# A two-layer transformer block on eight cores: causal masks added by four 64x64 matmul tiles, all expert weights spread by DMA, ScalarE's function table loaded at the start, and the first weights loaded in two pieces

## The chip, the cores and the metric

The kernel runs on all 8 NeuronCores of one Trainium2 chip. Each core takes 2 of the 16 batches of 256 tokens and works alone; nothing is exchanged. The metric is the device time in microseconds (us) of the slowest core. Engines are PE (TensorE, matmul), DVE (VectorE), ACT (ScalarE), POOL (GpSimd) and SP (SyncE, which only issues DMAs here).

## The reference

Two layers, each with attention and a feed-forward part that read the same normalized input and are added to `x`:

```
xn = _layernorm(x)
x = x + attn0(xn) + ffn0(xn)      # 16 heads of 16; ffn0: weights are lut[idx], silu(gate) * up, 688 wide
xn = _layernorm(x)
x = x + attn1(xn) + ffn1(xn)      # attn1 with rotary embedding; ffn1: 8 experts of 176, top 2 by softmax, and a shared one of 352
attn = jnp.where(causal, attn, -jnp.inf); probs = softmax(attn)
y = jnp.einsum('enc,ne->nc', eo, comb)      # comb: token x expert weights, zero but for the top 2
```

## The kernel before

Work is written as steps `KIND:r:j`. `r` is 0 and 1 for the core's two batches in layer 0, and 2 and 3 for the same batches in layer 1; `j` is a head pair (0 to 7) or a feed-forward tile of 128 rows. The table `ORDERS` gives each engine its own list of steps by hand, and each engine goes through its list strictly in order; semaphores join them. So a step that has to wait holds up all that stands behind it on its engine.

Products are made to nearly full precision from a high and a low part: helper `three` (L563) issues three 256-column fp32r matmuls (L565, L566, L567) for each product, and each operand is split into `HI` (a cast on ACT, L766) and `LO` (a subtraction on DVE or POOL).

Layer 0's feed-forward weights come from indices. For each of four chunks ACT computes eight `VALUE` steps (L776: an affine function of the lowest bit that gives one of two table entries) and DVE picks among them with seven `SELECT` steps (L879) by the other bits, which `BIT` steps (L871) extract. `DIFF` (L864) computes the differences of table entries that every `VALUE` needs. `WHI` (ACT) and `WLO` (POOL) then split the chunk.

Attention, by head pair: `MAX` (L627, four matmuls on the row halves 0 to 47 and 64 to 111 of the array, two each) gives the scores, `MXM` (L636) adds the causal mask to the two diagonal blocks of each half by a bf16 product of an identity and a mask of 128x128, and DVE reduces the maximum (L983, L984). `NM` transposes the maxima, SP copies them into the stack `stk`. `ST` (L655) makes the transposed scores with the maxima subtracted; in layer 0 `STM` (L664) adds the mask to them the same way, in layer 1 POOL masks the exponentials instead. ACT takes the exponentials; `PV` (L681, L684, column tiles of 32) multiplies with the values. The scores, transposes, projections and router steps share two PSUM pairs, `paira` and `pairb`, in turn.

`STK:r:j` is SP's copy of the split queries and keys of two head pairs into `stk`: six DMAs each. In layer 1 the router gives `comb`. `CT` (L606) transposes it; its high part goes to `combT`, its low part too, and to a row buffer that `KEEP` (L547) writes to DRAM. `SPREAD` (L554) reads it back to all 128 partitions for the first 8 expert tiles. The remaining 48 rows of each expert are packed one after another into 3 more tiles; for these `CB` (L616) makes the weights by three matmuls with an owner matrix `esel`, loaded by POOL, and ACT copies them to `combB` (L817). POOL multiplies hidden tiles by `combB` (L1089).

`WARM` steps are eight products of zeros each. `G` is gate and up of a feed-forward tile (12 matmuls), `D` its down projection (6), `H` the split of the hidden tile.

Of the kernel before, what the change touches and what calls it, by code (L numbers as in the profile page):

```python
# [80 lines left out]
PIECES = [("qkv0", "act", "dve"), ("wo0", "act", "dve"), ("qkv1", "act", "dve"),  # L81
# [13 lines left out]
UNIT_KINDS = ("X", "NM", "QK", "TR", "V", "VR", "OT", "CT", "CB", "MAX", "ST", "PROJ")  # L95
# [13 lines left out]
        LOAD:qkv0 LOAD:wo0 STK:0:0 STK:0:1 STK:0:2 STK:0:3 NM:0:0 NM:0:1 STK:1:0 STK:1:1 STK:1:2 STK:1:3 LOAD:qkv1  # L109
        NM:1:0 LOAD:dn1_0 NM:1:1 LOAD:gu1_0 LOAD:gu1_1 LOAD:dn1_1 LOAD:gu1_2 LOAD:gu1_5 LOAD:gu1_4 LOAD:dn1_3  # L110
        LOAD:gu1_3 LOAD:wo1 LOAD:dn1_5 LOAD:dn1_2 LOAD:dn1_6 LOAD:dn1_4 LOAD:gu1_6 STK:2:0 KEEP:2 STK:2:1 SPREAD:2
        STK:2:2 STK:2:3 NM:2:0 NM:2:1 STK:3:0 STK:3:1 STK:3:2 STK:3:3 NM:3:0 KEEP:3 SPREAD:3 NM:3:1 OUT:2 OUT:3
    """,
    "pe": """
        X:0 WARM:10 WARM:5 WARM:8 WARM:6 QK:0 X:1 WARM:7 V:0 WARM:4 WARM:11 MAX:0:0 MAX:0:1 MXM:0:0 WARM:0 MXM:0:1
        MAX:0:2 MXM:0:2 MAX:0:3 MXM:0:3 MAX:0:4 WARM:13 G:0:0 MXM:0:4 MAX:0:5 MXM:0:5 WARM:2 MAX:0:6 MXM:0:6 MAX:0:7
        MXM:0:7 NM:0:0 QK:1 NM:0:1 G:0:1 ST:0:0 ST:0:1 STM:0:0 STM:0:1 ST:0:2 STM:0:2 ST:0:3 STM:0:3 PV:0:0 ST:0:4
        STM:0:4 ST:0:5 STM:0:5 PV:0:1 ST:0:6 STM:0:6 MAX:1:0 MXM:1:0 PV:0:2 MAX:1:1 ST:0:7 STM:0:7 MXM:1:1 G:0:2
        MAX:1:2 MAX:1:3 MXM:1:2 MXM:1:3 G:0:3 D:0:0 MAX:1:4 MAX:1:5 MXM:1:4 G:1:0 D:0:1 MXM:1:5 NM:1:0 PV:0:3
        MAX:1:6 MAX:1:7 MXM:1:6 MXM:1:7 D:0:2 G:1:1 V:1 G:1:2 D:0:3 ST:1:0 ST:1:1 STM:1:0 STM:1:1 G:1:3 TR:0 NM:1:1  # L120
        PV:1:0 OT:0 D:1:0 D:1:1 ST:1:2 ST:1:3 STM:1:2 STM:1:3 G:0:4 G:0:5 ST:1:4 ST:1:5 STM:1:4 D:1:2 STM:1:5 PV:1:1
        ST:1:6 ST:1:7 STM:1:6 PV:1:2 STM:1:7 D:1:3 PROJ:0 D:0:4 D:0:5 PV:1:3 TR:1 G:1:4 OT:1 G:1:5 X:2 PROJ:1 QK:2
        G:2:0 WARM:3 D:1:4 D:1:5 G:2:1 VR:2 G:2:2 G:2:3 CT:2 D:2:0 X:3 D:2:1 G:2:4 G:2:5 MAX:2:0 MXM:2:0 MAX:2:1
        MXM:2:1 D:2:2 MAX:2:2 MXM:2:2 MAX:2:3 MXM:2:3 G:2:6 NM:2:0 QK:3 MAX:2:4 MXM:2:4 D:2:3 G:2:7 G:2:8 ST:2:0
        D:2:4 ST:2:1 MAX:2:5 MXM:2:5 D:2:5 MAX:2:6 MAX:2:7 MXM:2:6 MXM:2:7 G:2:9 D:2:6 CB:2 NM:2:1 PV:2:0 ST:2:2
        ST:2:3 G:2:10 G:2:11 ST:2:4 ST:2:5 PV:2:1 D:2:7 D:2:8 D:2:9 ST:2:6 MAX:3:0 MXM:3:0 G:2:12 ST:2:7 MAX:3:1
        MXM:3:1 PV:2:2 MAX:3:2 MAX:3:3 MXM:3:2 MXM:3:3 G:2:13 D:2:10 NM:3:0 PV:2:3 MAX:3:4 MAX:3:5 MXM:3:4 MXM:3:5
        D:2:11 G:3:0 TR:2 VR:3 G:3:1 ST:3:0 ST:3:1 G:3:2 D:2:12 MAX:3:6 CT:3 MXM:3:6 G:3:3 D:2:13 MAX:3:7 CB:3
        MXM:3:7 G:3:4 ST:3:2 ST:3:3 PV:3:0 NM:3:1 D:3:0 D:3:1 G:3:5 G:3:6 D:3:2 ST:3:4 ST:3:5 PV:3:1 D:3:3 D:3:4
# [21 lines left out]
        LNS:0 DIFF BIT:0:0 BIT:0:1 BIT:0:2 LNN:0 SELECT:0:0 X:0 LO:qkv0 BIT:0:3 BIT:1:0 SELECT:0:1 LNS:1 SELECT:0:2  # L151
        SELECT:0:3 SELECT:0:4 QK:0 SELECT:0:5 SELECT:0:6 LNN:1 BIT:1:1 BIT:1:2 SELECT:1:0 BIT:1:3 SELECT:1:1 X:1
        BIT:2:0 SELECT:1:2 SELECT:1:3 SELECT:1:4 MAX:0:0 MAX:0:1 MAX:0:2 SELECT:1:5 MAX:0:3 SELECT:1:6 MAX:0:4
        MAX:0:5 MAX:0:6 MAX:0:7 BIT:2:1 SELECT:2:0 SELECT:2:1 SELECT:2:2 QK:1 BIT:2:2 SELECT:2:3 SELECT:2:4 BIT:2:3
        BIT:3:0 SELECT:2:5 SELECT:2:6 BIT:3:1 BIT:3:2 G:0:0 MAX:1:0 G:0:1 BIT:3:3 MAX:1:1 SELECT:3:0 MAX:1:2 MAX:1:3
# [1015 lines left out]
```

## Time and profile before

| | us |
|---|---|
| median of 3 runs | 221.24 (220.41 to 221.31) |
| the profiled execution | 220.72 |
| its span on the slowest core (core 7) | 219.0 |
| spans of the eight cores | 216.5 to 219.0 |
| busy: PE, DVE, ACT, POOL | 190.7, 162.3, 131.6, 96.7 |

The span runs from the first to the last instruction; the time has about 1.7 us more around it. PE's busy time counts each matmul to its modelled end, so neighbours overlap in it and a full PE is not a PE at its peak.

### The profile page before, as it was taken

What the parts mean: (1) busy time and instruction counts of PE and PEld (TensorE: products, weight loads), DVE (VectorE), ACT (ScalarE), POOL (GpSimd) and SP (SyncE); (2) the same over time, 40 slices, a digit from 0 to 9 for tenths busy, and PEclk for the clock granted to TensorE, in tenths of its full rate; (3) what the DMA queues carried; (4) which work ended last, traced back from release to release, by engine and by line L of the source; (5) the groups of instructions that cost most, each with busy time, mean ns of one, the idle gap of its engine ahead of it and who ended that gap; (6) DMA issues with size and microseconds to landing.
All of it is one profiled execution on the core that took longest, in us unless ns stands there. A gap on an engine that the chain in (4) does not pass through costs nothing.

```text
span 219.0 us, 4589 instructions; the slowest of 8 cores (216.5 to 219.0 us)
## 1 busy us (share of the span) xinstructions
PE 190.7 (87%) x1706; PEld 163.3 (75%) x1706; DVE 162.3 (74%) x314; ACT 131.6 (60%) x224; POOL 96.7 (44%) x97
## 2 busy tenths in 40 slices
PE   0356298998999998998988998989999999999993
PEld 0355296684588987788977967878878988889993
DVE  1389999999699996647599483997696874345772
ACT  0699795987899758764866432437533546364320
POOL 5104004400243447164964995777781133273320
PEclk9988559998899999999999999999999999999999
DMA  3870356103657200697722577001653023000011
GB/s 97 223 250 0 58 97 104 33 4 49 107 89 164 82 18 2 190 250 288 197 91 41 93 201 154 0 1 28 106 101 63 0 72 128 0 0 3 0 48 51
DMA packets 10277, 19.07 MB, mean 87 GB/s; under 512 B 2560, under 2 KB 3984, under 8 KB 10000
## 3 DMA queue, kind: packets, MB, share of 16 engines
q1 hardware_dynamic: 10176, 18.68, 35.6%
q8 instruction: 14, 0.23, 0.4%
q0 software_dynamic: 80, 0.10, 0.2%
q14 instruction: 7, 0.06, 0.1%
HBM read 11.87 MB, written 0.54 MB: 57 GB/s over the span
## 4 chain that ended last, share of the span: by engine, by line
PE 52%; DVE 18%; SPq 3%; issue 3%; DMA 2%; ACT 2%; DVEq 0%
PE gu L565 5%; PE gu L566 5%; PE gu L567 5%; DVE values L879 4%; PE acc L565 4%; PE pv L681 4%; SPq L502 3%; PE acc L567 3%; PE acc L566 3%; PE pairb L655 3%; PE paira L655 2%; DVE mx L984 2%; PE pairb L565 2%; DVE mx L983 2%; DMA stk<-split 2%
## 5 line engine op out<-in xcount | busy, mean ns | idle before, releaser
L879 DVE COPY_PREDICATED values<-bits,values 128x1024 f32<-128x1024 uint16 (+1 forms) x28 | 38.3, 1393 | 3.0 <-ACT values L776 2.5
L565 PE MATMUL gu<-xT,wG 128*128 128x256 f32 x112 | 32.7, 292 | 0.0
L566 PE MATMUL gu<-xT,wG 128*128 128x256 f32 x112 | 31.5, 282 | 0.0
L567 PE MATMUL gu<-xT,wG 128*128 128x256 f32 x112 | 31.5, 281 | 0.0
L846 ACT ACTIVATE th<-gu 128x256 f32<-128x256 f32 (+1 forms) x40 | 15.3, 384 | 24.1 <-PE gu L567 23.9
L1059 POOL TENSOR_TENSOR hs<-hb,hs 128x256 fp32r<-128x256 f32 (+1 forms) x18 | 17.5, 979 | 26.6 <-ACT hs L855 26.5
L1089 POOL TENSOR_TENSOR hb<-hb,combB 128x256 f32<-128x256 f32 x22 | 17.8, 810 | 20.5 <-DVE hb L1022 19.1
L1015 DVE SCALAR_TENSOR_TENSOR th<-th,gu 128x256 f32<-128x256 f32 (+1 forms) x40 | 16.5, 413 | 12.6 <-ACT th L846 12.4
L855 ACT CAST hs<-hb 128x256 fp32r<-128x256 f32 (+1 forms) x40 | 16.0, 404 | 13.2 <-POOL hb L1089 9.0
L565 PEld LDWEIGHTS gu<-xT,wG 128*128 128x128 f32 x112 | 21.1, 188 | 1.0 <-DVE hb L1022 0.5
L566 PEld LDWEIGHTS gu<-xT,wG 128*128 128x128 f32 x112 | 21.2, 189 | 0.0
L567 PEld LDWEIGHTS gu<-xT,wG 128*128 128x128 f32 x112 | 21.1, 188 | 0.0
L776 ACT ACTIVATE values<-bit0b,lut,lutd 128x1024 f32<-128x1024 uint16 (+1 forms) x16 | 20.4, 1331 | 0.0
L776 ACT ACTIVATE values<-bits,lut,lutd 128x1024 f32<-128x1024 uint16 x16 | 18.7, 1233 | 2.6 <-POOL wA L1046 2.5
L1027 DVE TENSOR_TENSOR hs<-hb,hs 128x256 fp32r<-128x256 f32 x22 | 13.6, 625 | 8.5 <-ACT hs L855 8.4
L1046 POOL TENSOR_TENSOR wA<-values,wA 128x1024 fp32r<-128x1024 f32 (+1 forms) x3 | 6.5, 2163 | 28.6 <-ACT wA L781 27.7
L1053 POOL TENSOR_TENSOR wG<-rawG,wG 128x1024 fp32r<-128x1024 f32 x7 | 16.8, 2417 | 4.0 <-ACT wG L766 4.0
L1022 DVE SCALAR_TENSOR_TENSOR hb<-th,gu 128x256 f32<-128x256 f32 (+1 forms) x40 | 16.8, 421 | 2.4 <-POOL hs L1059 1.0
L565 PE MATMUL acc<-wA,hs 128*128 128x256 f32 x56 | 17.0, 303 | 0.3 <-DVE hs L1027 0.3
L828 ACT ACTIVATE prob<-pairb 128x768 f32<-128x768 f32 x17 | 13.8, 812 | 4.6 <-PE pairb L664 2.9
L711 PE MATMUL paira<-ident,xn 128*128 128x128 f32 x12 | 2.8, 379 | 15.2 <-DVE xn L937 15.2
L566 PE MATMUL acc<-wA,hs 128*128 128x256 f32 x56 | 15.6, 279 | 0.0
(199 smaller groups left out, 576.4 us busy)
## 6 DMA issues: line engine op xcount, KB each, us to landing
stk<-split SPq DMA_DIRECT2D x96, 64.0 KB, 2.3
rawG<-w_lin SPq DMA_DIRECT2D x7, 512.0 KB, 9.5
rawA<-w_lin SPq DMA_DIRECT2D x8, 256.0 KB, 4.5
combB<-comb_kept SPq DMA_DIRECT2D x2, 1024.0 KB, 6.2
rawQ<-w_lin SPq DMA_DIRECT2D x1, 776.0 KB, 5.7
idx<-idx SPq DMA_DIRECT2D x3, 256.0 KB, 7.1
rawB<-w_lin SPq DMA_DIRECT2D x1, 768.0 KB, 9.2
xt<-x_in SPq DMA_DIRECT2D x2, 256.0 KB, 5.6
```

What stands on the lines that cost most here:

```text
L565: pe.matmul(out, lhs(0), rhs(0), start=start, stop=False, **more)
L566: pe.matmul(out, lhs(0), rhs(1), start=False, stop=False, **more)
L567: return pe.matmul(out, lhs(1), rhs(0), start=False, stop=stop, **more)
L776: act.activation(value_of(r, j), bit_of(r, 0), ACT.Identity, scale=lutd[:, j:j + 1], bias=lut[:, 2 * j:2 * j + 1]).then_inc(value_done, 1)
L846: act.activation(th[rows, g % 2, :], gu[g % 2][rows, 0, :], ACT.Tanh, scale=0.5).then_inc(tanh_done, 1)
L855: act.copy(hs[rows, g % 3, 0, :], hb[rows, g % 2, :]).then_inc(h_hi, 1)
L879: dve.copy_predicated(value_of(r, kept), bit_of(r, bit), value_of(r, other)).then_inc(select_done, 1)
L1015: dve.scalar_tensor_tensor(th[rows, g % 2, :], th[rows, g % 2, :], 1.0, gu[g % 2][rows, 0, :], ALU.add, ALU.mult)\
L1022: dve.scalar_tensor_tensor(hb[rows, g % 2, :], th[rows, g % 2, :], 0.5, up_of(g, r, j), ALU.mult, ALU.mult).then_inc(hid_done, 1)
L1053: pool.tensor_tensor(piece(r, 1), raw_piece(r), piece(r, 0).bitcast(F32), ALU.subtract)\
L1059: pool.tensor_tensor(hs[rows, g % 3, 1, :], hb[rows, g % 2, :], hs[rows, g % 3, 0, :].bitcast(F32), ALU.subtract).then_inc(h_lo["pool"], 1)
L1089: pool.tensor_tensor(hb[:, g % 2, :], hb[:, g % 2, :], combB[:, j - TS, :], ALU.mult).then_inc(weighted, 1)
```

## The change

1. **Masks.** `MXM` and `STM` issue four matmuls of 64x64 tiles in place of two of 128x128. The identity is 64 wide and stands twice (rows 0 to 63 and 64 to 127), the mask too. The quarter of the block in which nothing is masked is left out, so two of the four take 256 columns and two take 128. Each row half writes its own PSUM bank, each column half its own 64 partitions.
2. **Expert weights.** The 48 remaining rows of each expert are dealt out 16 at a time, so that all three remaining tiles have the same owner pattern (16 rows per expert) and one plane of `combB` serves them. That plane is filled by a second DMA in `SPREAD`. `CB`, `esel` with its load, `combT` and the DVE step `CT` go. POOL waits at the first expert tile until both DMAs have landed.
3. **Function table.** ACT's first instruction is an `Exp` on two columns of constants, ahead of everything that waits for data.
4. **Early weights.** `qkv0` (1536 columns) is loaded and split as `qk0` (1024) and `v0` (512); `QK` waits for the first alone.
5. **Orders.** All five lists are written anew. SP's first loads are steps of its list now, in the same order as before.

```diff
-PIECES = [("qkv0", "act", "dve"), ("wo0", "act", "dve"), ("qkv1", "act", "dve"),
+PIECES = [("qk0", "act", "dve"), ("v0", "act", "dve"), ("wo0", "act", "dve"), ("qkv1", "act", "dve"),
...
-        X:0 WARM:10 WARM:5 WARM:8 WARM:6 QK:0 X:1 WARM:7 V:0 WARM:4 WARM:11 MAX:0:0 MAX:0:1 MXM:0:0 WARM:0 MXM:0:1
+        X:0 WARM:11 WARM:7 WARM:4 QK:0 WARM:0 X:1 WARM:3 V:0 MAX:0:0 MAX:0:1 MXM:0:0 WARM:13 WARM:5 MXM:0:1 MAX:0:2
...
-        VALUE:0:0 VALUE:0:1 X:0 HI:qkv0 VALUE:0:2 VALUE:0:3 VALUE:0:4 VALUE:0:5 VALUE:0:6 VALUE:0:7 QK:0 VALUE:1:0
+        VALUE:0:0 VALUE:0:1 X:0 HI:qk0 HI:v0 VALUE:0:2 VALUE:0:3 VALUE:0:4 VALUE:0:5 VALUE:0:6 VALUE:0:7 QK:0
...
-                    sp.wait_ge(comb_rows_done, r - B + 1)
-                    sp.dma_start(comb_kept[r - B], comb_rows).then_inc(comb_in_dram, 16)
+                    unit_read(sp, ("CT", r, None))
+                    sp.dma_start(comb_kept[r - B], comb_rows[:, :]).then_inc(comb_in_dram, 16)
...
                     sp.dma_start(combB[:, 0:NE, :], comb_kept[r - B].partition_broadcast(P)).then_inc(comb_spread, 16)
+                    sp.dma_start(combB[:, NE, :], comb_kept[r - B].unsqueeze(1).broadcast_to([NE, EPART, S]))\
+                        .then_inc(comb_spread, 16)
...
-                elif kind == "CB":
...
-                    for x, t in enumerate(range(NE, TE)):
-                        mm = pe.matmul(banks(s)[:, x // 2, (x % 2) * S:(x % 2 + 1) * S], esel(t),
-                                       combT[0:40, :], start=True, stop=True)
...
-                    for r2 in range(2):
-                        diag = banks(("MAX", r, j))[:, r2, :].rearrange("p (a c) -> p a c", c=P)[:, 0:4:3, :]
-                        mm = pe.matmul(diag, identb[:, :], maskb[:, 0:1, :].broadcast_to([P, 2, P]), start=False,
-                                       stop=True, skip_group_check=True)
+                    for half in range(2):
+                        for r2 in range(2):
+                            rows = slice(HALF_P * r2, HALF_P * (r2 + 1))
+                            diag = banks(("MAX", r, j))[HALF_P * half:HALF_P * (half + 1), r2, :]\
+                                .rearrange("p (a c) -> p a c", c=P)[:, 0:4:3, HALF_P * half:]
+                            mm = pe.matmul(diag, eyeb[rows, :], maskb[rows, 0, 0:HALF_P * (2 - half)].unsqueeze(1)
+                                           .broadcast_to([HALF_P, 2, HALF_P * (2 - half)]), start=False, stop=True,
+                                           skip_group_check=True)
...
+            act.wait_ge(neg_half_set, 1)
+            act.activation(rsum[:, :], negh[:, :], ACT.Exp)
...
-                        pool.wait_ge(comb_spread, 16 * (r - B + 1))
-                    elif j == TS + NE:
-                        unit_read(pool, ("CB", r, None))
-                    pool.tensor_tensor(hb[:, g % 2, :], hb[:, g % 2, :], combB[:, j - TS, :], ALU.mult).then_inc(weighted, 1)
+                        pool.wait_ge(comb_spread, 32 * (r - B + 1))
+                    pool.tensor_tensor(hb[:, g % 2, :], hb[:, g % 2, :], combB[:, min(j - TS, NE), :], ALU.mult).then_inc(weighted, 1)
```

DVE's start before (`lutd` is `DIFF`, `bits` are `BIT`, `xn` the normalized input, `values` a `SELECT`, `xT` and `wB` the low parts):

```order
L864 TENSOR_TENSOR lutd<-lut 128x8
L871 TENSOR_SCALAR bits<-idx 128x1024 x3
L937 TENSOR_SCALAR xn<-xt,mv,rstd 128x256 x2
L879 COPY_PREDICATED values<-bits,values 128x1024
L942 TENSOR_TENSOR xT<-paira,xT 128x512
L887 TENSOR_TENSOR wB<-rawB,wB 128x1536
```

And DVE's start now:

```order
L859 TENSOR_SCALAR bits<-idx 128x1024
L852 TENSOR_TENSOR lutd<-lut 128x8
L859 TENSOR_SCALAR bits<-idx 128x1024
L925 TENSOR_SCALAR xn<-xt,mv,rstd 128x256 x2
L859 TENSOR_SCALAR bits<-idx 128x1024 x2
L867 COPY_PREDICATED values<-bits,values 128x1024
L930 TENSOR_TENSOR xT<-paira,xT 128x512
L875 TENSOR_TENSOR wB<-rawB,wB 128x1024
L875 TENSOR_TENSOR wB<-rawB,wB 128x512
```

The first `BIT` stands ahead of `DIFF`, `xn` two `BIT` steps earlier, and the low part is made in two pieces.

SP's queue before, where layer 1's stack and expert weights are sent (`stk` rows are `STK:2:0` to `STK:2:3`):

```order
L502 DMA stk<-split 16x2x512 x6
L547 DMA comb_kept<-comb_raw 8x256
L502 DMA stk<-split 16x2x512 x6
L554 DMA combB<-comb_kept 128x2048
L502 DMA stk<-split 16x2x512 x12
```

And the same place now:

```order
L482 DMA stk<-split 16x2x512 x6
L539 DMA comb_kept<-comb_rows 8x256
L482 DMA stk<-split 16x2x512 x6
L546 DMA combB<-comb_kept 128x2048
L547 DMA combB<-comb_kept 128x1x256
L482 DMA stk<-split 16x2x512 x12
L505 DMA rawA<-w_lin 128x512
```

One more DMA stands between the second and third `STK` step, and the load of `dn1_4` has moved behind the fourth. `CT:2` on PE, which `KEEP:2` waits for, stood behind `G:2:3` and now stands behind `G:2:3 D:2:0 D:2:1`.

PE before, at the first transposed scores of batch 0 (`stk` is `ST`, `maskb` is `STM`):

```order
L655 MATMUL pairb<-stk 128x256 x4
L655 MATMUL paira<-stk 128x256 x4
L664 MATMUL pairb<-maskb,identb 128x256 x2
L664 MATMUL paira<-maskb,identb 128x256 x2
L655 MATMUL pairb<-stk 128x256 x4
```

And now:

```order
L643 MATMUL pairb<-stk 128x256 x4
L643 MATMUL paira<-stk 128x256 x4
L655 MATMUL pairb<-maskb,eyeb 64x2x64 x2
L655 MATMUL pairb<-maskb,eyeb 64x256 x2
L655 MATMUL paira<-maskb,eyeb 64x2x64 x2
L655 MATMUL paira<-maskb,eyeb 64x256 x2
L643 MATMUL pairb<-stk 128x256 x4
```

The order of the steps is the same here; each mask is four instructions instead of two. In the whole list there are 48 mask steps (32 `MXM`, 16 `STM`) before and now.

## Rows read from the trace of the kernel before

**Rows 1.** Head of the page.

```profile
span 219.0 us, 4589 instructions; the slowest of 8 cores (216.5 to 219.0 us)
```

**Rows 2.** Busy us of each engine (PE, PEld, DVE, ACT, POOL), clock, DMA, by stretch.

```profile
12.00:44.00 32.00, 22.04 (x168) 18.22 (x165) 31.49 (x47) 27.42 (x26) 7.38 (x4) 0.79 0.39 82
44.00:84.00 40.00, 38.38 (x357) 30.03 (x358) 37.51 (x55) 32.19 (x49) 12.03 (x9) 0.96 0.35 70
84.00:117.00 33.00, 31.11 (x287) 27.50 (x288) 22.10 (x45) 23.18 (x42) 20.30 (x18) 1.00 0.56 169
117.00:136.00 19.00, 17.09 (x134) 14.25 (x134) 11.44 (x40) 7.90 (x20) 14.65 (x12) 1.00 0.66 139
136.00:216.00 80.00, 78.95 (x745) 70.25 (x744) 55.86 (x123) 36.70 (x85) 38.41 (x46) 1.00 0.17 38
```

**Rows 3.** Timeline of the first 14 us: start, duration, instruction, idle before.

```profile
7.04 0.17 DVE L864 TENSOR_TENSOR lutd<-lut 128x8 f32<-128x8 f32 x1 [1.49 <-DMA lut<-lut_in]
...
7.62 1.28 ACT L776 ACT_TABLE_LOAD   x1 [7.62 <-DVE bits L871]
...
8.92 2.37 ACT L776 ACTIVATE values<-bits,lut,lutd 128x1024 f32<-128x1024 uint16 x2
...
11.32 1.32 DVE L879 COPY_PREDICATED values<-bits,values 128x1024 f32<-128x1024 uint16 x1 [2.47 <-ACT values L776]
11.94 1.47 ACT L766 CAST wB<-rawB 128x1536 fp32r<-128x1536 f32 x1 [0.18 <-DMA rawB<-w_lin]
...
13.32 6.91 ACT L776 ACTIVATE values<-bits,lut,lutd 128x1024 f32<-128x1024 uint16 x6
13.45 1.76 DVE L887 TENSOR_TENSOR wB<-rawB,wB 128x1536 fp32r<-128x1536 f32 x1 [0.23 <-ACT wB L766]
...
15.35 0.55 PE L565 MATMUL pairb<-xT,wB 128*128 128x256 f32 x1 [2.27 <-DVE wB L887]
```

**Rows 4.** Timeline of DVE, 57 to 60 us.

```profile
59.15 0.43 DVE L983 TENSOR_REDUCE mx<-paira 128x2 f32<-128x256 f32 x1 [1.57 <-PE paira L636]
```

**Rows 5.** Timeline of PE, 59.4 to 61.3 us: start and duration of groups.

```profile
59.49 0.40 PE L684 MATMUL pv<-prob,vaug 128*32 128x128 f32 x8
59.83 0.50 PE L627 MATMUL pairb<-stk 48*128 48x256 f32 x4
...
60.66 0.39 PE L664 MATMUL paira<-maskb,identb 128*128 128x256 bf16 x2
60.89 0.38 PE L636 MATMUL pairb<-maskb,identb 128*128 128x256 bf16 x2
```

**Rows 6.** Timeline of PE, 141.7 to 142.6 us.

```profile
141.73 0.40 PE L627 MATMUL paira<-stk 48*128 48x256 f32 x4
142.06 0.39 PE L636 MATMUL paira<-maskb,identb 128*128 128x256 bf16 x2
142.21 0.36 PE L565 MATMUL acc<-wA,hs 128*128 128x256 f32 x1
```

**Rows 7.** Timeline of PE, 173.0 to 173.9 us.

```profile
173.14 0.40 PE L655 MATMUL pairb<-stk 49*128 49x256 f32 x4
173.47 0.38 PE L565 MATMUL gu<-xT,wG 128*128 128x256 f32 x1
```

**Rows 8.** Timeline of SP's DMA issues, 117 to 136 us.

```profile
121.06 0.59 SPq L547 DMA_DIRECT2D comb_kept<-comb_raw  x1
...
125.55 0.52 SPq L554 DMA_DIRECT2D combB<-comb_kept  x1
```

**Rows 9.** Timeline of PE, two waits between 119 and 136 us.

```profile
119.67 0.60 PE L606 MATMUL pairb<-ident,comb 128*40 128x128 f32 x4 [0.90 <-DVE comb L973]
...
135.51 0.51 PE L627 MATMUL pairb<-stk 48*128 48x256 f32 x4 [0.76 <-DMA stk<-split]
```

**Rows 10.** Timeline of PE around the first `CB`.

```profile
147.30 0.28 PE L567 MATMUL acc<-wA,hs 128*128 128x256 f32 x1
147.51 0.61 PE L616 MATMUL pairb<-combT,wB 40*128 40x256 f32 x3
```

More of the change, by code:

```diff
@@ L108 @@
     "sp": """
[L109 to L112, printed above, removed]
+        XL:0 IDX:0 LUT IDENT LOAD:qk0 LOAD:v0 LOAD:wo0 IDX:1 MASKS XL:1 IDX:2 IDX:3 ROPE STK:0:0 STK:0:1 STK:0:2
@@ L113 @@
+        STK:0:3 LOAD:qkv1 NM:0:0 NM:0:1 STK:1:0 STK:1:1 STK:1:2 STK:1:3 NM:1:0 NM:1:1 LOAD:gu1_0 LOAD:dn1_0
+        LOAD:dn1_1 LOAD:gu1_2 LOAD:gu1_1 LOAD:gu1_5 LOAD:gu1_6 LOAD:gu1_4 LOAD:wo1 LOAD:gu1_3 LOAD:dn1_5 LOAD:dn1_2
+        LOAD:dn1_3 LOAD:dn1_6 STK:2:0 KEEP:2 STK:2:1 SPREAD:2 STK:2:2 STK:2:3 LOAD:dn1_4 NM:2:0 NM:2:1 STK:3:0
+        STK:3:1 STK:3:2 STK:3:3 NM:3:0 KEEP:3 SPREAD:3 NM:3:1 OUT:2 OUT:3
     """,
     "pe": """
-        X:0 WARM:10 WARM:5 WARM:8 WARM:6 QK:0 X:1 WARM:7 V:0 WARM:4 WARM:11 MAX:0:0 MAX:0:1 MXM:0:0 WARM:0 MXM:0:1
@@ L120 @@
[L120 to L129, printed above, removed]
@@ L150 @@
     "dve": """
[L151 to L155, printed above, removed]
@@ L161 @@
-        H:2:11 G:2:13 MAX:3:4 H:2:12 H:2:13 MAX:3:5 TR:2 G:3:0 LT:3 G:3:1 MAX:3:6 CT:3 G:3:2 MAX:3:7 G:3:3 YF:2
-        G:3:4 H:3:3 H:3:4 G:3:5 G:3:6 H:3:5 H:3:6 G:3:7 OT:2 G:3:8 H:3:7 G:3:9 H:3:8 TR:3 G:3:10 H:3:9 G:3:11 H:3:10
-        OT:3 YA:2 H:3:11 G:3:12 G:3:13 YA:3 H:3:12 H:3:13 YF:3
+        LNS:0 BIT:0:0 DIFF BIT:0:1 LNN:0 BIT:0:2 BIT:0:3 SELECT:0:0 X:0 LO:qk0 LO:v0 BIT:1:0 SELECT:0:1 LNS:1
+        SELECT:0:2 SELECT:0:3 SELECT:0:4 QK:0 SELECT:0:5 SELECT:0:6 LNN:1 BIT:1:1 BIT:1:2 SELECT:1:0 SELECT:1:1
@@ L660, in _ @@
                 elif kind == "STM":
-                    for r2 in range(2):
-                        diag = banks(("ST", r, j))[:, r2, P:3 * P].rearrange("p (a c) -> p a c", c=P)
-                        mm = pe.matmul(diag, identb[:, :], maskb[:, 1:2, :].broadcast_to([P, 2, P]), start=False,
-                                       stop=True, skip_group_check=True)
+                    for half in range(2):
+                        for r2 in range(2):
+                            rows = slice(HALF_P * r2, HALF_P * (r2 + 1))
+                            diag = banks(("ST", r, j))[HALF_P * half:HALF_P * (half + 1), r2, P:3 * P]\
+                                .rearrange("p (a c) -> p a c", c=P)[:, :, 0:HALF_P * (half + 1)]
+                            mm = pe.matmul(diag, eyeb[rows, :], maskb[rows, 1, HALF_P * (1 - half):].unsqueeze(1)
+                                           .broadcast_to([HALF_P, 2, HALF_P * (half + 1)]), start=False, stop=True,
+                                           skip_group_check=True)
                     mm.then_inc(unit_ready, 1)
```

191 lines of the change are left out of this document (92 added, 99 removed).

## The prediction

> **What bounds the kernel now.** I read the page's head first: the slowest core's span is 219.0 us [rows 1], and the profiled time 1.7 us more. Then I cut the span into stretches, because the average hides that two engines take turns. From 12 to 84 us DVE is busy 31.49 of 32 and 37.51 of 40 us [rows 2]: it picks layer 0's weights from the table and reduces the score maxima, and nothing else there is as full. From 84 us on PE is the full engine, 31.11 of 33 us, and 78.95 of 80 us from 136 to 216 [rows 2]. Between them lies a stretch (117 to 136 us) in which PE is busy 17.09 of 19 us and waits in two places [rows 2, 9]. So the change has to be priced in four places: the start, the DVE stretch, the stretch around 117 to 136, and the PE stretch behind it. What it saves on an engine that is not the full one there is worth nothing.
>
> **The start.** ACT loads its function table only when its first input is there, at 7.62 us, and loses 1.28 us; the first two `VALUE` instructions then take 2.37 us, and DVE stands 2.47 us until 11.32 us [rows 3]. With the table loaded while everyone waits for data, and one `BIT` done ahead of `DIFF`, ACT can begin when `DIFF` ends, at 7.04 + 0.17 = 7.21 us, 1.7 us sooner, and the first `SELECT` can run at 9.6 us. But the gain has to pass a second gate. ACT's next `VALUE` instructions stand behind the split of the early weights, which waits for their landing, at 11.94 us [rows 3]. The load in two pieces helps only in part: the first piece has two thirds of the bytes, so it lands sooner, but not before ACT is free at about 9.6 + 0.6 = 10.2 us counts, and not later than 11.94 us; I take 10.8 us. The second piece ends where the whole ended, at 11.94 us, and its cast takes a third of 1.47 us, so the six `VALUE` instructions start at about 12.45 us instead of 13.32 us. They are what DVE's next selections wait for. The start is therefore worth 0.85 us; the bounds are 0 (ACT held by the second piece, which lands up to 0.9 us later) and 1.7 us. The low part of the first piece takes DVE two thirds of 1.76 us, about 1.2 us, so `QK:0` starts near 13 us, not at 15.35 us [rows 3]. PE has time to spare there; this 2.3 us is not added.
>
> **The masks, unit by unit.** One mask step is two matmuls that end 0.22 us after the ones ahead of them when these are a mask step too (61.05 to 61.27 us, start plus duration) [rows 5]. Behind scores, which use half the rows, it is 142.13 to 142.45 us, 0.32 us [rows 6]: 0.10 us more, the price of changing to the full array with bf16 weights. From a mask step to a full-array matmul there is no price: 142.45 to 142.57 us, one pitch of 0.12 us [rows 6]. From scores to a full-array matmul of fp32r it is 173.54 to 173.85 us, 0.31 us, so 0.19 us over the pitch [rows 7]; and from `PV` to scores four matmuls take 59.89 to 60.33 us, 0.44 us for two pitches of 0.12 us, again 0.20 us [rows 5].
>
> Now four 64x64 matmuls. Scores show two row halves running at once into two banks, since four matmuls fit in two pitches [rows 5]; `PV` shows column tiles running at once in one bank, eight matmuls of 128 columns in 0.40 us [rows 5]. No row shows both at once. If it works, a unit lasts one pitch of 0.11 us instead of 0.22 us and saves 0.11 us. If the tiles run one after another the columns are 256 + 256 + 128 + 128, three pitches, 0.33 us. I take the first, as both halves of it are shown. The new price is on the way out: a mask step followed by `G` or `D` now changes the tiling, 0.19 us, where it cost nothing. One followed by scores or `PV` pays what it paid before.
>
> From 136 us on the new list of PE has 12 mask steps, 8 of them followed by `G` or other full-array work, and one that follows such work (0.10 us more): 8 x 0.19 + 0.10 - 12 x 0.11 = +0.3 us. So where PE is full the masks give nothing and cost a little. Between 84 and 136 us are 8 more; PE waits in that stretch and I take 0. In the DVE stretch it is the other way round: from 49.5 to 59 us eight mask steps stand one behind the other with scores and `PV` on the way to the second batch's first maximum, and DVE stands 1.57 us for it, until 59.15 us [rows 4]. Eight steps by 0.11 us, most of them followed by scores or `PV`, less one exit, are 0.7 us; ACT's exponentials also pace this, so I take 0.6 us. The bounds are 0 and 0.9 us; the 1.57 us of idle time caps it.
>
> The Trainium skill, "TensorEngine Tiling (Array Packing)", section "Key Properties", says that a change of tiling mode, not of the tile alone, drains the array. The 0.10, 0.19 and 0.20 us above are the trace's form of this. By that rule the step from half-row tiles to 64x64 tiles drains too, which is what I count; a rival below has it free. The page "TensorE: Matmul & The Clock Gate", Part 3, says that tiles in distinct row and column groups run together, each starting about 4 ns behind the last. By that the unit would last 0.12 us instead of the 0.11 us taken here, which moves the sum by 0.1 us.
>
> **The expert weights.** `CB` costs PE 147.58 to 148.12 us, 0.54 us, the first time [rows 10]; the second stands behind scores in the same tiling, three pitches, 0.35 us. Both go, and both lie where PE is full: -0.9 us. ACT's two copies, DVE's two steps and POOL's DMA go as well; ACT (36.70 of 80 us) and POOL are not full there [rows 2] and this is worth 0. Against it stands one more DMA in `SPREAD`. SP issues `STK:2:0` to `STK:2:3` without a pause, with `KEEP` 0.59 us and `SPREAD` 0.52 us among them [rows 8]; PE waits 0.76 us for the third of these steps, until 135.51 us, and every later matmul is behind that wait [rows 9]. One more issue moves it by 0.55 us with its gap, and its 128 KB, an eighth of `SPREAD`'s megabyte, add a little in the same queue. I take +0.6 us, bounds 0 (PE's queue gets there later anyway) and 1.5 us (`KEEP:2` also waits for a `CT:2` that stands behind two more `D` steps). That these `D` steps fill the 0.90 us wait at 119.67 us [rows 9] gives nothing: what PE gains there it waits for at 135.51 us.
>
> **The sum.** Start -0.85, DVE stretch -0.6, stack and spread +0.6, `CB` -0.9, late masks +0.3: -1.45 us. Against the profiled execution of 220.72 us this is 219.3 us; its time was 0.5 us under the median of the runs, 221.24 us, which gives 219.8 us. I take 219.6 us.
>
> **The rivals.**
>
> *The early gain does not arrive* (219.6 + 1.45 = about 221.0 us, no change to be told). Its place is the third chunk or the SP queue: ACT's `VALUE:2:0` waits for POOL's split of the first chunk, and layer 1 for six DMAs a step. The new load order, with `dn1_4` behind `STK:2:3`, can hold ACT too. For it: PE's two waits between 119 and 136 us show a stretch set by latencies. Against it: DVE's stretch is so full that an earlier start must show at its end.
>
> *The tiles do not run together*, the slower side. Then a unit is 0.33 us instead of 0.11 us. The late masks cost 12 x 0.22 = 2.6 us more, the four `STM` and four `MXM` steps between 84 and 136 us up to 0.9 us, and the 0.6 us of the DVE stretch are lost: 219.6 + 4.1 = 223.7 us. It decides from 0.09 us more per unit on (1.45 us over 16 units). For it: no row has row and column tiles at once. Against it: each kind alone runs so, and the banks are apart by row half as in the scores.
>
> *No price between half-row and 64x64 tiles.* Some 8 late mask steps behind scores then save another 0.10 us each, and about as many in the DVE stretch: 219.6 - 1.3 = 218.3 us.
>
> **How the numbers follow.** My forecast has 0.46, of its own range 218.6 to 220.6 us; the early gain lost 0.24; the tiles apart 0.13; the free change of tiling 0.17. A difference under 0.5%, 1.1 us, cannot be told from none in this kernel, so the line to faster is at 220.1 us. The forecast's mass is 0.36 below it and 0.10 above; the lost gain is 0.19 within the bound, 0.01 faster and 0.04 slower; the free change is faster; the tiles apart are slower. That makes faster 0.54, same 0.29, slower 0.17. The range runs from 217.2 us, the free change with the start's full 1.7 us, to 222.6 us, between the lost gain and the tiles apart.
>
> **What the new profile would show.** ACT's table load within the first 2 us, and the first `SELECT` near 9.6 us. The six `VALUE` instructions from about 12.45 us. `QK:0` near 13 us. Each mask step ending about 0.11 us behind the last, 0.21 us behind scores, and the next `G` or `D` 0.31 us behind it. DVE's wait before `MAX:1:0` shorter by 0.6 us. The PE wait on the stack no shorter than 0.76 us. From `MAX:2:4` to PE's end 0.6 us less. I am wrong if the four tiles end apart, if ACT is held by `v0`'s landing well beyond 12 us, or if a wait over 1 us stands on PE in the stretch from 136 us on. PE's clock is a further unsure term: it was granted 0.96 from 44 to 84 us [rows 2], and a low piece moved to another place moves the time by up to 1 us.

## The result

| | us, median of 4 | ratio to before, 95% interval |
|---|---|---|
| before | 221.28 (220.41 to 222.38) | |
| changed | 223.99 (223.17 to 224.76) | 1.0109 [1.0077, 1.0141] |

The changed kernel is slower by 1.1%; the medians are 2.7 us apart. That is outside the range on record, and on the side that had 0.17. Ratios, here and below, leave out executions in which a whole die ran disturbed and those over 1.5% above the fastest of their kernel; medians take all.

The first view to read is the one of the cores, since the metric is the slowest of eight. Span and mean granted clock, changed kernel:

```profile
core 0: 216.0 us, clock 0.976
core 1: 218.8 us, clock 0.967
core 2: 220.6 us, clock 0.961
core 3: 217.5 us, clock 0.976
core 4: 219.1 us, clock 0.977
core 5: 215.4 us, clock 0.984
core 6: 221.5 us, clock 0.938
core 7: 216.5 us, clock 0.976
```

Four cores (0, 3, 5, 7) are shorter than the slowest of before by 1.5 us or more [rows 1]; the time is made by core 6, which has the lowest clock. Below, a low piece is a stretch in which the granted clock is half of full speed. Core 6 has one from 51.0 to 64.6 us, core 0 has none there. Four stretches of core 6, the first two of them on core 0, and the first on core 7 of the kernel before (busy us of PE, PEld, DVE, ACT, POOL, each with its instructions, then clock, DMA share, GB/s):

```profile
51.00:65.00 14.00, 14.00 (x122) 8.61 (x120) 9.83 (x15) 11.16 (x17) 3.30 (x2) 0.51 0.60 96
65.00:84.00 19.00, 19.00 (x206) 16.53 (x204) 18.37 (x29) 13.82 (x22) 4.87 (x4) 1.00 0.07 13
...
132.00:137.00 5.00, 5.00 (x29) 4.20 (x28) 1.40 (x3) 0.37 (x1) 1.99 (x2) 0.66 0.71 130
137.00:216.00 79.00, 78.10 (x765) 68.65 (x764) 51.28 (x120) 36.66 (x86) 39.37 (x49) 1.00 0.21 46
```

```profile
51.00:65.00 14.00, 13.21 (x170) 9.27 (x166) 13.34 (x23) 13.27 (x22) 4.43 (x3) 1.00 0.61 97
65.00:84.00 19.00, 18.49 (x198) 15.88 (x190) 17.77 (x26) 14.39 (x24) 7.85 (x6) 1.00 0.09 14
```

```profile
51.00:65.00 14.00, 13.49 (x130) 8.59 (x131) 12.07 (x21) 12.08 (x18) 4.10 (x3) 0.88 0.54 90
```

For 14 us core 6 was granted 0.51 of 2.4 GHz, the lower level of 1.2 GHz. PE was busy all the time, 14.00 of 14.00 us, and did 122 matmuls where core 0 did 170. DVE, the full engine of this stretch in [rows 2], fell to 9.83 us of work. Core 7 of before has a low piece in the same place (0.88), but it lasts 3.4 us and not 13.7. The price can be read between the first matmuls of two steps, `ST:0:2` and `CT:2`. Timeline of PE on core 6, and on core 0:

```profile
49.96 0.50 PE L643 MATMUL pairb<-stk 49*128 49x256 f32 x4 [0.80 <-ACT prob L816]
...
121.64 0.60 PE L600 MATMUL pairb<-ident,comb 128*8 128x128 f32 x4 [0.16 <-DVE comb L960]
```

```profile
50.44 0.50 PE L643 MATMUL pairb<-stk 49*128 49x256 f32 x4 [0.80 <-ACT prob L816]
...
117.33 0.60 PE L600 MATMUL pairb<-ident,comb 128*8 128x128 f32 x4 [0.15 <-DVE comb L960]
```

71.68 us against 66.89 us: the low piece costs core 6 4.8 us (the other seven cores take 66.7 to 67.2 us). All eight cores had waited the same 0.80 us; only one fell. In the kernel before, this wait is shorter, 0.68 us, on core 7 as on all others:

```profile
51.51 0.50 PE L655 MATMUL pairb<-stk 49*128 49x256 f32 x4 [0.68 <-ACT prob L828]
```

So ACT sets the pace here, and 0.12 us of what the small mask tiles save ahead of this step PE spends waiting.

A second kind of low piece is short (3.4 us) and stands near 130 us: on cores 1, 2, 4 and 6 of the changed kernel (from 136, 137, 127 and 133 us), on none of before. The timeline of PE on core 2 has a wait just ahead of it, the last line here, four times the 0.76 us of [rows 9]:

```profile
118.21 0.60 PE L600 MATMUL pairb<-ident,comb 128*8 128x128 f32 x4 [0.15 <-DVE comb L960]
121.81 0.66 PE L703 MATMUL paira<-ident,xn 128*128 128x128 f32 x4 [1.23 <-DVE xn L925]
126.79 0.50 PE L611 MATMUL pairb<-stk 48*128 48x256 f32 x4 [0.68 <-DMA stk<-split]
136.47 0.50 PE L611 MATMUL pairb<-stk 48*128 48x256 f32 x4 [3.10 <-DMA stk<-split]
```

Core 2's stretch behind it:

```profile
137.00:141.00 4.00, 4.00 (x24) 3.79 (x24) 3.96 (x8) 1.02 (x2) 3.37 (x4) 0.58 0.13 34
```

From `CT:2` to the end core 2 takes 220.6 - 118.21 = 102.4 us and core 0 98.7 us: 3.7 us for the longer wait and the low piece together. Of these 2.7 us lie ahead of the matmul at 136.47 us (`MAX:2:4`) and 1.0 us behind it, so the wait costs more than the low clock. Not every late piece stands behind such a wait: core 1's does (2.25 us), but core 4's is over before its wait of 2.01 us ends at 135.31 us, and core 6's begins 2.3 us behind a wait of 1.10 us. Core 7 waited 1.41 us and kept the clock.

The mean clock of the slowest core says how often this is so: changed, 0.937 to 0.939 in all four executions; before, 0.961 to 0.983 in the 60 compared, and 0.947 in one more, of 225.18 us.

**The steps that the prediction named.** ACT and DVE at the start, timeline of core 6:

```profile
0.79 1.28 ACT L756 ACT_TABLE_LOAD   x1 [0.79 <-PEq L1144]
...
6.57 2.37 ACT L771 ACTIVATE values<-bits,lut,lutd 128x1024 f32<-128x1024 uint16 x2 [4.28 <-DVE lutd L852]
...
8.97 1.31 DVE L867 COPY_PREDICATED values<-bits,values 128x1024 f32<-128x1024 uint16 x1 [0.79 <-ACT values L771]
...
10.50 1.57 ACT L761 CAST wB<-rawB 128x1024 fp32r<-128x1024 f32 x2 [0.86 <-DMA rawB<-w_lin]
11.57 1.83 DVE L875 TENSOR_TENSOR wB<-rawB,wB 128x1024 fp32r<-128x1024 f32 x2 [0.72 <-ACT wB L761]
11.97 2.38 ACT L771 ACTIVATE values<-bits,lut,lutd 128x1024 f32<-128x1024 uint16 x2
12.94 0.55 PE L559 MATMUL pairb<-xT,wB 128*128 128x256 f32 x1 [0.73 <-DVE wB L875]
```

The six `VALUE` instructions start at 11.97 us instead of 13.32 us [rows 3] (over the eight cores at 11.31 to 12.46 us, in before at 12.71 to 13.35 us). Mask steps on PE, timeline of core 7 at 48 us, and of core 6 at 145 us:

```profile
47.76 0.39 PE L643 MATMUL paira<-stk 49*128 49x256 f32 x4
48.08 0.30 PE L655 MATMUL pairb<-maskb,eyeb 64*64 64x128 bf16 x4
48.16 0.33 PE L655 MATMUL paira<-maskb,eyeb 64*64 64x128 bf16 x4
```

```profile
144.73 0.40 PE L611 MATMUL paira<-stk 48*128 48x256 f32 x4
145.06 0.30 PE L623 MATMUL paira<-maskb,eyeb 64*64 64x256 bf16 x4
145.29 0.38 PE L559 MATMUL acc<-wA,hs 128*128 128x256 f32 x1
```

By start plus duration the first mask step ends 0.23 us behind the scores (48.15 to 48.38, 145.13 to 145.36), where it was 0.32 [rows 6], and the second 0.11 us behind the first. So the four tiles of a step run at once. The `D` matmul behind ends 0.31 us later, at 145.67.

### The profile page after: what moved, and what is told of

It reads as the page before. It is cut to its first block, busy times and chain, and to the rows that moved or that the text cites. A ratio compares the mean times of both kernels' runs of the same rounds, so it can differ in the third digit from the quotient of the medians.

```text
span 221.5 us, 4757 instructions; the slowest of 8 cores (215.4 to 221.5 us)
## 1 busy us (share of the span) xinstructions
PE 194.7 (88%) x1796; PEld 164.5 (74%) x1796; DVE 159.8 (72%) x309; ACT 129.8 (59%) x222; POOL 94.0 (42%) x96
## 4 chain that ended last, share of the span: by engine, by line
PE 47%; DVE 13%; DMA 6%; SPq 5%; issue 4%; POOL 3%; ACT 2%; DVEq 0%; ACTq 0%
PE gu L559 6%; PE gu L560 5%; PE gu L561 5%; SPq L482 4%; PE acc L559 3%; DMA stk<-split 3%; PE pv L673 3%; DVE values L867 3%; PE acc L561 2%; PE acc L560 2%; DMA rawG<-w_lin 2%; PE pairb L611 2%; DVE mx L967 2%; PE pairb L643 2%; PE paira L643 2%
## 5 line engine op out<-in xcount | busy, mean ns | idle before, releaser
L1039 POOL TENSOR_TENSOR hs<-hb,hs 128x256 fp32r<-128x256 f32 (+1 forms) x18 | 15.5, 866 | 31.6 <-ACT hs L843 31.5
L1067 POOL TENSOR_TENSOR hb<-hb,combB 128x256 f32<-128x256 f32 x22 | 16.6, 759 | 24.5 <-DVE hb L1005 21.5
L998 DVE SCALAR_TENSOR_TENSOR th<-th,gu 128x256 f32<-128x256 f32 (+1 forms) x40 | 16.6, 415 | 10.8 <-ACT th L834 10.7
L1010 DVE TENSOR_TENSOR hs<-hb,hs 128x256 fp32r<-128x256 f32 x22 | 11.2, 513 | 17.2 <-ACT hs L843 17.2
L816 ACT ACTIVATE prob<-paira 128x768 f32<-128x768 f32 x17 | 13.8, 811 | 10.2 <-PE paira L643 8.2
L1026 POOL TENSOR_TENSOR wA<-values,wA 128x1024 fp32r<-128x1024 f32 (+1 forms) x3 | 7.3, 2434 | 26.5 <-ACT wA L776 26.3
```

Of the source, the lines that this page charges most:

```text
L998: dve.scalar_tensor_tensor(th[rows, g % 2, :], th[rows, g % 2, :], 1.0, gu[g % 2][rows, 0, :], ALU.add, ALU.mult)\
L1039: pool.tensor_tensor(hs[rows, g % 3, 1, :], hb[rows, g % 2, :], hs[rows, g % 3, 0, :].bitcast(F32), ALU.subtract).then_inc(h_lo["pool"], 1)
L1067: pool.tensor_tensor(hb[:, g % 2, :], hb[:, g % 2, :], combB[:, min(j - TS, NE), :], ALU.mult).then_inc(weighted, 1)
```

## The experiments

The theory: at constant work the change shortens the kernel a little, but it gives the slowest core low pieces, (a) one of about 14 us behind 50 us, from the small mask tiles in a stretch that has no dense matmuls, (b) one of 3.4 us near 130 us, behind longer waits for the stack. The rivals: the loss lies in the mask units themselves, in the new lists, or in the table load. A filler is work on PE that computes nothing. The clock is the mean of the slowest core over the executions compared. The last two columns count, in each kernel's one profiled execution, the cores of eight with a low piece of 13.7 us or more that starts behind 50 us, and with one that starts between 127 and 144 us; before has none of either.

| kernel | ratio, 95% interval | median, us | clock | long | late |
|---|---|---|---|---|---|
| changed | 1.0109 [1.0077, 1.0141] | 223.99 | 0.937 to 0.939 | 1 | 4 |
| 1 changed, masks of before | 1.0046 [0.9997, 1.0094] | 224.26 | 0.958 to 0.977 | 0 | 1 |
| 2 before, new masks | 1.0167 [1.0083, 1.0251] | 226.92 | 0.930 to 0.946 | 3 | 2 |
| 3 changed, lists of before | 1.0147 [1.0079, 1.0214] | 225.87 | 0.939 to 0.953 | 2 | 5 |
| 4 before, early table load | 0.9989 [0.9953, 1.0026] | 221.93 | 0.961 to 0.976 | 0 | 0 |
| 5 changed, early and late filler | 1.0002 [0.9970, 1.0034] | 221.43 | 0.960 to 0.984 | 0 | 1 |
| 6 as 1, late filler | 0.9921 [0.9887, 0.9954] | 220.02 | 0.969 to 0.984 | 0 | 0 |
| 7 as 1, lists of before | 1.0050 [1.0015, 1.0085] | 222.62 | 0.952 to 0.984 | 0 | 3 |
| 8 before, new masks and a filler | 1.0559 [1.0497, 1.0621] | 234.19 | 0.912 to 0.941 | 7 | 0 |
| 9 changed, early filler alone | 1.0032 [1.0006, 1.0058] | 221.63 | 0.959 to 0.974 | 0 | 4 |
| 10 changed, late filler alone | 1.0110 [1.0066, 1.0155] | 223.63 | 0.946 to 0.954 | 1 | 2 |
| 11 as 1, early and late filler | 0.9956 [0.9931, 0.9982] | 219.79 | 0.966 to 0.984 | 0 | 0 |
| 12 as 7, no early table load | 1.0050 [1.0022, 1.0078] | 222.26 | 0.952 to 0.977 | 0 | 1 |

Each ratio is to executions of before made beside it: their median was 221.89 us for 1 to 4, 221.14 us for 5 to 8 and 221.01 us for 9 to 12. What was expected of each kernel stands below in the order of the numbers; in these texts e1_after_full_masks is 1 and e3_after_old_lists is 3.

**1 to 4: which part.**

```diff
-                            mm = pe.matmul(diag, eyeb[rows, :], maskb[rows, 0, 0:HALF_P * (2 - half)]
...
+                        mm = pe.matmul(diag, identb[:, :], maskb[:, 0:1, :].broadcast_to([P, 2, P]), start=False,
```

That is 1; 2 is the same edit the other way, in the kernel before. 3 gives the changed code the lists of before without its `CB` and `ESEL` steps and DVE's `CT`; 4 adds the two lines of the early `Exp` to the kernel before.

> The changed kernel with the mask steps as before (two 128x128 matmuls each); everything else, the lists too, as changed. Theory M (the 64x64 tiles give TensorE so much less to do in the stretches full of scores that the low clock is granted there, late and for longer): the low pieces behind 45 us go, no core's mean clock is under 0.96, and the time is 220 to 220.5 us. Theory O (the new lists make TensorE wait longer for the stack and the scores, and the low clock follows from the waits): low pieces at 127 to 137 us stay, the slowest core stays at a clock of 0.94 to 0.96, and the time is 223 to 224.5 us.

> The kernel before with the mask steps of the change alone (four 64x64 matmuls), its own lists. Theory M: more cores with low pieces behind 45 us, slowest core near a clock of 0.94, time 222.5 to 224 us. Theory O: 221 to 221.5 us, as before: the masks' own sum is plus 0.3 us late and minus 0.6 us early.

> The changed code with the lists of before (the CB, ESEL and DVE CT steps left out, qkv0 split in two in its place). Theory M: 64x64 masks are still in, so low pieces at 50 to 56 us or later stay and the time is 222 to 224 us. Theory O: the time is that of my forecast, 219.5 to 220.5 us.

> The kernel before with the function table loaded first, nothing else. Both theories: the first ACT values at about 7.6 us instead of 8.92 us, but the second batch of values still behind the landing of the early weights (13.3 us), so 221.0 us, within 0.5 us of before.

The masks alone make the kernel before slower by 1.7%, and of these five the three kernels with the small tiles (changed, 2, 3) are the slow ones. Two more pairs differ in the masks alone, changed and 1 (1.0109 and 1.0046, intervals that overlap) and 3 and 7 (1.0147 and 1.0050). Granted clock of 2's slowest core, in 40 slices of 5.6 us, in tenths:

```profile
PEclk9997587997559999999999996999999999999999
```

The three slices from the tenth on are the 14 us piece, on three of its cores; the 6 behind is a late one. The lists are not the cause of either: 3 has both kinds of piece with the old ones. The table load alone gives nothing that can be told; in the profile of 4 the first values start at 8.69 us and not at the 7.6 us expected, as DVE had waited for `lut` until 8.08 us. 1 came out between the two theories: the long piece is gone, but one core has a late one, and its time, 0.5% over before by the ratio, is not the 220 to 220.5 us of the first theory. 2 and 3 lost more than the first theory gave them.

**5 to 8: fill the waits.** The late filler is useless full-array products, into a bank that the next step owns, ahead of a wait for `xn` or the stack. The early one is a `WARM` step ahead of `ST:0:2`, where PE stood 0.80 us.

```diff
+                    if r == 2 and j in (2, 4):
+                        keep_busy(s, {2: 5, 4: 8}[j])
                     if j % 2 == 0:
                         pe.wait_ge(stk_loaded[j // 2], 96 * (r + 1))
...
+                    if r == 3:
+                        keep_busy(s, 8)
                     pe.wait_ge(xn_done, r + 1)
...
-STM:0:1 ST:0:2
+STM:0:1 WARM:20 ST:0:2
```

> The changed kernel with products added that have no use, in the places where TensorE waits: one WARM step ahead of ST:0:2 (wait of 0.8 us), eight 256-column products ahead of X:3 (1.2 us), five ahead of MAX:2:2 and eight ahead of MAX:2:4 (0.5 to 3 us). Theory M (the 64x64 tiles themselves leave too little work in the stretch full of scores and masks): the 13.7 us long low pieces from about 51 us on stay on one or two cores, the late ones go, 222 to 223.5 us. Theory W (the waits alone bring the low clock): no low piece behind 45 us on any core, 219.5 to 220.5 us.

> The changed kernel with the masks of before and the fillers at X:3, MAX:2:2 and MAX:2:4 only. If the low pieces near 130 us come from the waits of the new stage around the stack, they go, and the time is that of an undisturbed core, 218.5 to 220 us, faster than before by 0.5 to 1%. If they do not come from the waits, the time is that of e1_after_full_masks, 221 to 223 us.

> All parts of the change but the masks, with the lists of before: table first, two early pieces, expert weights by DMA. Against e3_after_old_lists it differs in the masks alone: theory M says 3 us or more faster than that, 220 to 221 us, without the 13.7 us low pieces. Against e1_after_full_masks it shows the new lists: if these bring the low pieces near 130 us, none here.

> The kernel before with 64x64 masks, and two 256-column products of no use on the full array ahead of each ST of layer 0 (16 steps, 32 products, 0.24 us a step). If the low clock at 52 us comes of too little array work (theory M), the filler brings the full clock back: no 13.7 us low piece, 221 to 222.5 us although TensorE has 4 us more work, against 224 to 227 us without the filler. If it is the change of tiling itself, the low pieces stay and the time is 226 us or more.

With work that computes nothing added in front of its waits, 5 is 1.1% shorter than the changed kernel and level with before. It fits neither theory: no core has the long piece, but one keeps a late one, and the time is over 220.5 us. With the masks of before and the late filler (6) it is under before by 0.8%. 7 was expected at 220 to 221 us and took 222.62 us: it has no long piece, but three late ones without the new lists, so the new lists are not needed for them. 8 has two useless products ahead of each `ST` of layer 0, behind the wait for its bank, and went the other way, by 5.6%. Stretch 55 to 80 us on its core 6, and on its core 7, the one that did not fall:

```profile
55.00:80.00 25.00, 25.00 (x172) 16.98 (x173) 12.77 (x23) 13.36 (x19) 5.04 (x3) 0.52 0.50 96
...
55.00:80.00 25.00, 25.00 (x282) 19.87 (x273) 21.75 (x37) 20.83 (x31) 10.53 (x7) 1.00 0.50 103
```

Seven of eight cores had such a piece, of 17 to 24 us. PE is busy 25.00 of 25 us on both cores: a busy PE did not bring the clock back by itself here. These products stood behind the wait, on the path, and lengthened it: core 7, with no low piece behind 30 us, takes 220.3 us where core 7 of run 2, also without one, takes 217.1 us. The rest is low clock. This is what the record had for the second theory, that the change of tiling brings the low piece; each product of 8 adds such changes too, so 8 does not tell why it has more and longer pieces than 2.

**9 to 12: the two fillers apart, the best version, and the expert weights.**

```diff
-STM:0:1 ST:0:2
+STM:0:1 WARM:20 ST:0:2
```

This is 9, nothing else. 10 has the lines in `MAX` and `X` alone. 11 is 6 with the `WARM` step. 12 is 7 without

```diff
-            act.wait_ge(neg_half_set, 1)
-            act.activation(rsum[:, :], negh[:, :], ACT.Exp)
```

so that the expert weights by DMA and the first weights in two pieces are what is left of the change.

> The changed kernel with one WARM step more (eight products of zeros), ahead of the wait for the third ST step of layer 0, where PE stood idle 0.80 us; masks by 64x64 tiles as in the change. Theory A (two separate stretches in which the slowest core falls to 1.2 GHz: one behind 50 us that the small mask tiles bring about together with that idle time, one at 127 to 141 us that PE's waits for the stack bring about): the 13.7 us pieces behind 50 us are gone, the 3.4 us pieces at 127 to 141 us stay, and the time is 222.2 us, ratio 1.004. Rival B (the early pieces come from the mask tiles alone, whatever stands beside them): 13.7 us pieces stay and the time is that of the changed kernel, 224 us, ratio 1.012. Rival C (the late fillers did all of it): as B.

> The changed kernel, masks by 64x64 tiles, with useless 256-column products ahead of three waits at 118 to 136 us only (X:3, MAX:2:2, MAX:2:4), and nothing added at 50 us. Theory A: the late 3.4 us pieces are gone but a core with 13.7 us at 1.2 GHz behind 50 us remains in most executions: 223 us, ratio 1.008. Rival C (the late pieces were all of the loss): 221.4 us, ratio 1.000.

> The changed kernel with the masks of the kernel before (128x128) and with all fillers, the WARM step ahead of the third ST step and the useless products ahead of three late waits. Theory A: with full masks no 13.7 us piece arises with or without the early filler, so this is the time of the version without it, 220.0 us, ratio 0.992; at best 3.4 us pieces near 50 us go as well and it is 219.3 us, ratio 0.989. Rival (the gain of that version was luck of one chip): ratio 0.997 or more.

> The kernel before with its own lists and its 128x128 masks; of the change only the expert weights by DMA (no CB, one more DMA in the queue ahead of the last two stack steps) and the first weights in two pieces; no early table load. By the terms of the prediction: stack wait +0.6 us, CB -0.9 us, so 221.0 us, ratio 0.999. Theory A (the longer waits for the stack bring pieces at 1.2 GHz at 127 to 141 us on one or more cores): those pieces are there, cores without them are 0.3 to 1 us shorter than before, and the time is 222.2 us, ratio 1.005. If neither pieces nor a longer time show, the late pieces come from the early table load or from the new lists.

One `WARM` step at 50 us takes 1.0109 to 1.0032, 1.7 us, near the 1.004 expected. The late filler alone gives nothing (1.0110, where 1.008 was expected): a core with its piece at 50 us is then the slowest. The clock of 9 and of 10, slowest cores, in 40 slices:

```profile
PEclk9996589889999999999999999699999999999999
```

```profile
PEclk9998599996559999999999999999999999999999
```

In 9 the piece at 50 us is gone from all cores and four late ones stand; the slowest core of 10 has the early one alone. But cores 4 and 7 of 10 still have a late piece, behind waits for the stack of 1.40 and 1.73 us that the filler did not cover: with the small tiles the late filler takes late pieces away from some cores only. A maximum over cores hides one cause behind another, so each had to be taken away in the presence and in the absence of the other. 11 has neither, on any core, and its 0.9956 lies between the two expectations, 0.992 and 0.997. The intervals of 6 and 11 overlap, so no gain of the early filler can be told where the masks are full.

7 and 12 show (b) by itself: neither has the small tiles or the new lists, 12 not the early table load either, and both are at 1.0050. What is left are the expert weights by DMA and the first weights in two pieces; the latter were not tried alone. SP's issues and the PE wait behind them, core 4 of run 7, then its stretches:

```profile
124.94 0.66 SPq L547 DMA_DIRECT2D combB<-comb_kept  x1
125.64 8.63 SPq L482 DMA_DIRECT2D stk<-split  x12
```

```profile
136.43 0.80 PE L611 MATMUL pairb<-stk 48*128 48x256 f32 x4 [3.29 <-DMA stk<-split]
```

```profile
132.00:142.00 10.00, 6.71 (x37) 6.25 (x36) 5.71 (x11) 1.17 (x3) 5.44 (x6) 0.66 0.34 67
142.00:212.00 70.00, 69.38 (x668) 60.99 (x667) 44.01 (x103) 33.20 (x79) 33.05 (x40) 1.00 0.19 41
```

The issue of `SPREAD`'s second DMA takes 0.66 us, near the 0.55 us taken. PE then waits 3.29 us for the stack and has a low piece of 6.8 us, from 135.3 us on, which begins within that wait, and the core ends at 221.4 us; core 2 of the same execution has no such wait and no low piece and ends at 214.8 us. How long SP takes to issue the twelve stack DMAs does not explain the wait. The same group on core 7 of this execution with the wait behind it, and on core 2 of the kernel before, where PE did not wait at all:

```profile
124.11 7.90 SPq L482 DMA_DIRECT2D stk<-split  x12
135.60 0.51 PE L611 MATMUL pairb<-stk 48*128 48x256 f32 x4 [3.99 <-DMA stk<-split]
```

```profile
125.17 9.43 SPq L502 DMA_DIRECT2D stk<-split  x12
```

## Why the prediction was wrong

**The start** was right in mechanism and too careful: the second gate opened at 11.97 us against 12.45 taken, a gain of 1.35 us for 0.85, and `QK:0` starts at 12.94 us for 13. The first piece of the weights had landed by 10.50 us for 10.8, and the second by 11.45 us, when its cast began, for 11.94.

**The DVE stretch**, -0.6 us, rested on a wait that the code does not make. The idle time of 1.57 us before `MAX:1:0` [rows 4] was read from one core, the slowest, which had itself a low piece of 3.4 us from 52.6 us. Timeline of DVE on core 1 of the kernel before, where no bracket means no wait:

```profile
57.76 0.42 DVE L983 TENSOR_REDUCE mx<-paira 128x2 f32<-128x256 f32 x1
```

None of cores 0 to 6 of before has this wait, and so none had it to give. The same step in the changed kernel, core 7, is 2.1 us earlier:

```profile
55.62 0.42 DVE L966 TENSOR_REDUCE mx<-paira 128x2 f32<-128x256 f32 x1
```

Over the seven cores without a low piece there it starts at 55.62 to 57.55 us, in before, core 7 left out, at 57.23 to 59.28 us: about 1.6 us, little more than the start gave. Core 6 waits 2.49 us for PE at this step, behind its low piece.

**The mask units** were right: 0.11 us each, 0.23 behind scores, all four tiles at once, and a price on the way out. The Trainium skill, "TensorEngine Tiling (Array Packing)", section "Key Properties", has a change of tiling mode drain the array; the trace agrees, 0.31 us from the mask step to the matmul behind it, where one pitch is 0.12 us. The rival with a free change of tiling falls, and so does the one with tiles apart, though the result came out on its side. (The 1.3 us of the free change do not follow from its about sixteen steps of 0.10 us.)

**Stack and spread**, +0.6 us with an upper bound of 1.5, was mis-sized: the stack wait before `MAX:2:4` is 0.62 to 3.10 us on seven cores of the changed kernel (core 6 has none), up to 3.99 us in 7, and at most 0.76 us in before. I had priced one issue and its bytes, and the issue was right (0.66 us). What holds the stack longer on some cores stays open: the issue of the twelve DMAs takes 7.54 to 8.57 us on the cores of the changed kernel and 7.50 to 9.43 us on those of before. Whether it is contention between the spread and the stack was not tried.

**`CB`** and the late masks were to give 0.6 us from `MAX:2:4` to the end. Over the cores without a low piece behind `MAX:2:4`, the median of this time is 83.5 us in before and 83.4 us in the changed kernel: 0.1 us for 0.6. The runs part the terms. With the lists of before, leaving out `CB` takes it from 83.5 to 83.0 us with full masks (7 and 12) and from 83.7 to 82.7 us with small ones (2 and 3), so `CB` gave 0.5 to 1.0 us for 0.9. The small masks added 0.2 us with `CB` and took off 0.3 us without it, for +0.3 taken. The new lists, which the sum put at nothing, cost 0.7 to 0.8 us: 83.4 us in the changed kernel against 82.7 us in 3, 83.8 us in 1 against 83.0 us in 7 and 12. They took most of it back.

**The early gain lost**, a rival with 0.24, came true on quiet cores: core 7 is 1.9 us ahead at `X:2` (99.24 against 101.18 us on core 1 of before) and 0.3 us ahead at `MAX:2:4` (132.95 against 133.25), having waited 1.23 us for `xn` and 1.41 for the stack.

**The step that failed** is the last one, the clock. The prediction read 0.96 from 44 to 84 us [rows 2] and allowed for "up to 1 us" from a low piece in another place. It is 4.8 us on core 6, in that very stretch. The stretch from 49.5 to 59 us had been priced as a chain of eight mask steps in which shorter is better; that the low piece there could become four times as long was not asked. Of the loss itself this is 1.7 us: with that piece gone (9) the kernel is still at 221.63 us, since the next slow cores carry the second failed term, the wait for the stack, with 2.7 us on core 2 and 1.0 us of low clock behind it. With the masks of before and the stack waits filled (6) the ratio is 0.9921, about what was forecast, but by another way. The condition on record for being wrong, a wait over 1 us on PE from 136 us on, was all but met: 3.10 us, until 136.47.

The Trainium skill, "TensorE: Matmul & The Clock Gate", section "HAM oscillation — how this bites in real kernels", tells of a PE that falls to the lower clock behind each wait for a DMA and starts the next piece of work slow. The late pieces of cores 1 and 2 agree with it (2.25 and 3.10 us of wait, then 1.2 GHz). The early piece does not follow from it alone: 0.80 us of wait on all eight cores, one fell; and core 6 then stayed low with PE busy 14.00 of 14.00 us. There the measurement decides.

**What stays open.** Why, of cores with the same program and the same waits, one falls and another does not. By which property the small tiles make the low piece at 50 us long: it was 13.7 us in all seven cases with them and no filler there (changed, 2, 3, 10), and 3.4 us in the only two with full masks (before, 6). It can be the size of the matmuls, their shorter time with the longer wait, or the change of tiling; the early filler removes the piece and does not tell these apart. What holds the stack. Tiled masks in layer 1 alone were not tried.

## What to carry to other kernels

When the metric is the slowest core, read the granted clock of all cores before pricing anything, and read a wait on a quiet core too: a stall that only the slowest core shows may be the clock's, not the code's. Saving array time in a stretch that PE spends on small tiles and short waits can cost more than it saves. Useless full-array work in front of a wait cost nothing that could be told here and removed the long low pieces, though not all late ones; behind the wait it was on the path. The version to keep is the change without its mask part, with late filler: 220.02 us, 0.8% under before, or 219.79 us and 0.4% with the early filler too.

## What the runs showed of the hardware

- PE stayed at 1.2 GHz for 14 us (changed kernel) and for 17 to 24 us (run 8) while it was busy without a pause, in stretches of scores, masks and `PV`; on another core the same program ran the same stretch at 2.4 GHz.
- A low piece at 50 us lasted 13.7 us in every kernel with 64x64 mask tiles and no filler there, and 3.4 us in the two executions with 128x128 masks that had one.
- One step of zero products in a 0.80 us wait took the ratio to before from 1.0109 to 1.0032, 1.7 us.
- Four 64x64 bf16 matmuls in row and column tiles run at once: a step of four adds 0.11 us to another in front of it, where two of 128x128 added 0.22 us.
- Twelve small DMAs of the same shape took SP 7.50 to 9.43 us to issue on the cores of one kernel (before), and the wait for them did not follow this time: none behind 9.43 us of issue, 3.99 us behind 7.90 us (run 7).
